# Row maxima of a quad in two shared rows, P·V in pairs of groups, and a later end chain

**Trace summary.** One profiled execution on the slowest core, in us unless ns is written; L12 is line 12 of the kernel. 1 busy time (PEld: TensorE's weight loads), 2 busy tenths in 40 slices (PEclk: granted clock), 3 DMA queues, 4 the chain that ended last, 5 costly groups with the idle time before them and its releaser, 6 DMA issues.

```text
span 457.7 us, 7410 instructions
## 1 busy us (share of the span) xinstructions
PE 316.0 (69%) x2023; PEld 219.4 (48%) x2023; DVE 238.8 (52%) x958; ACT 199.1 (43%) x451; POOL 201.2 (44%) x265
## 2 busy tenths in 40 slices
PE   0567787979898798987888685213986888877000
PEld 0334553654554555545554244202976777766000
DVE  3348765775768467666663103485453434332472
ACT  1314454654556565565536531210642434433341
POOL 9500045542315423154223440323688777776042
PEclk9999898997999699997999756555998999999555
DMA  2711343110566316110200000000111121121611
GB/s 82 176 52 42 87 154 96 40 36 22 185 180 202 82 49 207 50 47 8 66 3 3 0 23 0 24 1 17 51 38 45 51 52 54 53 54 40 189 46 47
DMA packets 29469, 30.39 MB, mean 66 GB/s; under 512 B 4327, under 2 KB 20246, under 8 KB 29430
## 3 DMA queue, kind: packets, MB, share of 16 engines
q1 hardware_dynamic: 26934, 24.82, 19.2%
q0 software_dynamic: 2496, 5.12, 4.2%
HBM read 17.66 MB, written 10.94 MB: 63 GB/s over the span
## 4 chain that ended last, share of the span: by engine, by line
PE 42%; DVE 15%; SPq 13%; issue 10%; POOL 10%; DMA 5%; ACT 4%; POOLq 0%; ACTq 0%; DVEq 0%
PE S L893 7%; PE S L701 7%; PE X L883 6%; PE O L718 6%; PE X L684 5%; SPq L329 5%; DVE junk L1159 3%; SPq L321 2%; POOL rstd_e L429 2%; PE M L728 2%; POOL y_rows L586 2%; POOL probs L581 2%; PE M L758 1%; SPq L353 1%; DMA probs<-h_rows,take_from 1%
## 5 line engine op out<-in xcount | busy, mean ns | idle before, releaser
L1159 DVE CUSTOM_DVE_ANT_0 junk<-X,mask 128x512 f32<-128x512 f32 (+3 forms) x256 | 114.0, 486 | 64.3 <-PE X L684 64.0
L1025 ACT ACTIVATE probs<-S 128x512 f32<-128x512 f32 x160 | 92.8, 599 | 73.1 <-PE S L701 72.9
L460 POOL TENSOR_SCALAR_AFFINE_SELECT probs<-probs 128x512 f32<-128x512 f32 (+1 forms) x80 | 43.5, 545 | 157.8 <-ACT probs L1025 157.8
L701 PE MATMUL S<-qx,kx 128*128 128x512 f32 (+3 forms) x256 | 86.1, 405 | 8.7 <-DMA qx<-max_out 8.7
L684 PE MATMUL X<-kx,qx 128*128 128x512 f32 (+3 forms) x256 | 76.1, 354 | 15.3 <-DVE maxes L1159 7.7
L1071 ACT ACTIVATE probs<-X,cols 128x128 f32<-128x128 f32 x156 | 44.5, 370 | 53.5 <-PE X L883 53.4
L701 PEld LDWEIGHTS S<-qx,kx 128*128 128x128 f32 x256 | 46.1, 211 | 43.9 <-ACT probs L1025 20.2
L684 PEld LDWEIGHTS X<-kx,qx 128*128 128x128 f32 x256 | 50.5, 207 | 27.1 <-DVE maxes L1159 16.0
L718 PE MATMUL O<-probs,v_pad 128*32 128x256 f32 (+3 forms) x512 | 53.4, 498 | 2.9 <-ACT o_spread L978 2.9
L893 PE MATMUL S<-w2s,probs 128*128 x312 | 44.8, 288 | 10.7 <-ACT probs L1071 6.7
L581 POOL DMA_INDIRECT probs<-h_rows,take_from x39 | 38.1, 978 | 25.4 <-DVE put_to L1380 13.8
(11 more groups left out here) (221 smaller groups left out, 379.9 us busy)
## 6 DMA issues: line engine op xcount, KB each, us to landing
kx<-k_rows SPq DMA_DIRECT2D x12, 256.0 KB, 2.7
qx<-q_rows SPq DMA_DIRECT2D x48, 64.0 KB, 2.5
q_rows<-q_out SPq DMA_DIRECT2D x9, 256.0 KB, 3.0
k_rows<-k_out SPq DMA_DIRECT2D x9, 256.0 KB, 3.7
qx<-max_out SPq DMA_DIRECT2D x128, 2.0 KB
w1s<-in_L_ffn_w SPq DMA_DIRECT2D x2, 1024.0 KB, 5.6
w2s<-in_L_ffn_w SPq DMA_DIRECT2D x4, 512.0 KB, 7.8
v_pad<-y_rows SPq DMA_DIRECT2D x8, 256.0 KB, 5.2
```

Source lines behind the costliest of these rows:

```text
L460: pool.affine_select(out=v, in_=v, compare_op=ALU.is_ge, fill=0.0, base=0, pattern=pattern, channel_multiplier=-1).then_inc(masked, 1)
L701: mm = pe.matmul(S[:, (NU * g + u) % 3, col:col + T - P * ch], kx[:, g % RING, ch * P:(ch + 1) * P], qx[:, g % RING, head, ch * P:T], star ...
L1025: act.activation(probs[:, g % 2, u * 512:(u + 1) * 512], S[:, (NU * g + u) % 3], ACT.Exp, scale=SCALE).then_inc(exps, 1)
L1159: dve.tensor_tensor_reduce(out=junk[:, k % 2, 0:width], in0=X[:, f % 3, col:col + width], in1=mask[:, T - width:T], scale=1.0, scalar=LOWE ...
```

**Old kernel.**

| what | before |
|---|---|
| median of 3 runs | 456.23 us (450.65 to 456.88) |
| profiled execution: its time / its span | 459.57 us / 457.7 us |
| TensorE matmul busy | 316.0 us (69%) |
| VectorE, ScalarE, GpSimd busy | 238.8, 199.1, 201.2 us |
| L701 scores, L684 tiles for the maxima, L718 P·V: TensorE busy | 86.1, 76.1, 53.4 us |
| DMAs qx<-max_out | 128 of 2 KB |
| chain that ended last: TensorE, VectorE, SyncE's queue (SPq), issue, GpSimd | 42%, 15%, 13%, 10%, 10% |

**Reference program.**

```python
h = layernorm(x) * (1 + ca) + sa
q, k, v = (split_heads(h @ W + b) for W, b in ((Wq, bq), (Wk, bk), (Wv, bv)))
att = softmax(where(causal, q @ k.T / sqrt(8), -inf))
x = x + ga * (layernorm((att @ v) @ Wo + bo) * gamma + beta)
h = layernorm(x) * (1 + cb) + sb
logits = (h @ gate_w + gate_b) / 0.9
...
x = x + gb * layernorm(sum over the top 2 experts of share * (gelu(h @ w1 + b1) @ w2 + b2))
```

**Patch.** The two rows of the maxima move from rows 24 and 25 of each head to rows 126 and 127 of the whole quad, so that one DMA of 8 KB fills a row for all four heads. kx has its ones in these two rows alone. The fills, which compute the scores before the maxima are known, read rows 0 to 125. The tails of k_rows in DRAM are written by 5 DMAs, before by 2. Groups 0 and 1 of P·V are issued together in step 3, groups 2 and 3 in step 7 (before: steps 1, 3, 5, 7). In the fourth quad the steps of the second half of the end chain move on all engines: on VectorE statistics from 1 to 3, shift from 2 to 5, logits from 8 to 9; on ScalarE normalising from 3 to 6, h2 from 5 to 8; on TensorE the turn from 4 to 7, logits from 7 to 9; on GpSimd both jobs by one slot.

```diff
     HEAD = 32
-    MAX_ROW = 3 * DH
+    TAIL = 3 * DH
+    MAX_ROW = P - 2
...
-            tail_k = k_rows.rearrange("b h r t -> (b h) r t")
+            tail_k = k_rows.rearrange("b (q j) r t -> (b q) j r t", j=4)
             tail_q = q_rows.rearrange("b h r t -> (b h) r t")
             many = (B - 1) * H
-            sp.dma_start(tail_k[:, MAX_ROW:MAX_ROW + 2, :], tails[:, 0:1, :].to_broadcast([many, 2, T])).then_inc(tails_saved, 16)
-            sp.dma_start(tail_k[:, MAX_ROW + 2:HEAD, :], tails[:, 1:2, :].to_broadcast([many, 6, T])).then_inc(tails_saved, 16)
-            sp.dma_start(tail_q[:, MAX_ROW:HEAD, :], tails[:, 1:2, :].to_broadcast([many, 8, T])).then_inc(tails_saved, 16)
+            for j in range(4):
+                n = HEAD - TAIL - (2 if j == 3 else 0)
+                sp.dma_start(tail_k[:, j, TAIL:TAIL + n, :], tails[0:many // 4, 1:2, :].to_broadcast([many // 4, n, T])).then_inc(tails_saved, 16)
+            sp.dma_start(tail_k[:, 3, HEAD - 2:HEAD, :], tails[0:many // 4, 0:1, :].to_broadcast([many // 4, 2, T])).then_inc(tails_saved, 16)
+            sp.dma_start(tail_q[:, TAIL:HEAD, :], tails[:, 1:2, :].to_broadcast([many, HEAD - TAIL, T])).then_inc(tails_saved, 16)
...
             def max_rows(g):
                 sp.wait_ge(max_lo, g + 1)
-                for j in range(4):
-                    for half in range(2):
-                        at = HEAD * j + MAX_ROW + half
-                        sp.dma_start(qx[at:at + 1, g % RING, j, :].bitcast(F32).rearrange("o (t p) -> o t p", p=P),
-                                     max_out[TT * j:TT * (j + 1), g % 2, half, :].bitcast(F32)).then_inc(max_saved[g % 2], 16)
+                for half in range(2):
+                    at = MAX_ROW + half
+                    sp.dma_start(qx[at:at + 1, g % RING, :, :].bitcast(F32).rearrange("o j (t p) -> o (j t) p", p=P),
+                                 max_out[:, g % 2, half, :].bitcast(F32)).then_inc(max_saved[g % 2], 16)
...
-            pool.memset(rows_k[:].rearrange("q (j r i) -> q j r i", j=4, i=DH)[:, :, 3, 0:2], 1.0).then_inc(rows_set, 1)
-            pool.memset(rows_k[:].rearrange("q (j r i) -> q j r i", j=4, i=DH)[:, :, 3, 2:DH], 0.0).then_inc(rows_set, 1)
+            tail_of = rows_k[:].rearrange("q (j r i) -> q j r i", j=4, i=DH)
+            pool.memset(tail_of[:, 0:3, 3, :], 0.0).then_inc(rows_set, 1)
+            pool.memset(tail_of[:, 3, 3, 0:DH - 2], 0.0).then_inc(rows_set, 1)
+            pool.memset(tail_of[:, 3, 3, DH - 2:DH], 1.0).then_inc(rows_set, 1)
...
-                        if q == 3 and n == 0:
+                        if q == 3 and n == 1:
                             inv_sqrt(r_var, vare_e, rstd_e, r_rstd, e)
-                        if q == 3 and n == 3:
+                        if q == 3 and n == 4:
                             h2_rows_of(e)
...
-                    mm = pe.matmul(X[:, f % 3, col:col + P * (tile + 1)], qx[:, r, head, tile * P:(tile + 1) * P], kx[:, r, 0:P * (tile + 1)],
+                    mm = pe.matmul(X[:, f % 3, col:col + P * (tile + 1)], qx[0:MAX_ROW, r, head, tile * P:(tile + 1) * P],
+                                   kx[0:MAX_ROW, r, 0:P * (tile + 1)],
...
-                    pe.wait_ge(max_saved[g % 2], 128 * (g // 2 + 1))
+                    pe.wait_ge(max_saved[g % 2], 32 * (g // 2 + 1))
...
-                    if e >= 0 and u == 4:
+                    if e >= 0 and u == 7:
                         end_turn_x(e, *((max_lo, g + 2) if g + 1 < G else (y_norm, TT * (e + 1))))
-                    if e >= 0 and u == 7:
+                    if e >= 0 and u == 9:
                         end_logits(e)
...
-                    if g > 0 and u % 2 == 1 and u < 9:
+                    if g > 0 and u in (3, 7):
+                        values(g - 1, u // 2 - 1)
                         values(g - 1, u // 2)
...
-                        if q == 3 and u == 3:
+                        if q == 3 and u == 6:
                             r_normalise(e)
-                        if q == 3 and u == 5:
+                        if q == 3 and u == 8:
                             end_h2(e)
...
-                        if q == 3 and u == 1:
+                        if q == 3 and u == 3:
                             r_stats(e)
-                        if q == 3 and u == 2:
+                        if q == 3 and u == 5:
                             shift_of(mv_e, rstd_e, shift_e, r_rstd, r_shift, e)
-                        if q == 3 and u == 8:
+                        if q == 3 and u == 9:
                             add_logits(e)
...
```

More of the change, by code:

```diff
@@ L298, in _ @@
             load_x(0)
-            sp.wait_ge(rows_set, 3)
+            sp.wait_ge(rows_set, 4)
             sp.dma_start(rows_a[COL_C:NA, :], c).then_inc(rows_in, 16)
@@ L375, in _ @@
                     if g % QUADS == 1:
-                        sp.wait_ge(tails_saved, 48)
+                        sp.wait_ge(tails_saved, 96)
                         sp.wait_ge(qk_saved, 96 * (b + 1))
@@ L950, in k_high @@
                 if b == 1:
-                    act.wait_ge(tails_saved, 48)
+                    act.wait_ge(tails_saved, 96)
                 act.activation(k_out[:, 0, :], M[:], ACT.Identity, bias=cols[:, COL_BK:COL_BK + 1]).then_inc(k_hi, 1)
@@ L1165, in max_split @@
                 if g >= 2:
-                    dve.wait_ge(max_saved[g % 2], 128 * (g // 2))
+                    dve.wait_ge(max_saved[g % 2], 32 * (g // 2))
                 turned = M[0:NMAX, 0:P]
```

**Outcome.** Faster: a run takes 4.3% less time than it did.

| kernel | median | ratio to the kernel before, 95% interval |
|---|---|---|
| before, in the same session | 455.69 us (450.65 to 456.88, 4 runs) | |
| changed | 435.01 us (433.20 to 436.87, 4 runs) | 0.957 [0.948, 0.965] |

The account below looks back on a forecast made before the run. TensorE's waits at the head of its program order, with slower matmuls after long waits, were taken to set the pace. Gains 3.8 + 4 - 1 + 7 + 3 + 1 = 17.8 us, less 4 us, gave 442 us, range 432 to 453.

Parts of the forecast that it names:

- new waits: At bank M, as logits end in the last step just before the next batch needs it: 4 us taken off.
- later end chain: In the fourth quad, moved steps cover most of TensorE's waits at the turn of norm_r: 7 of 10.7 us, plus slow matmuls.
- slow matmuls: Score matmuls after the norm_r waits: shorter waits give back about 1 us in each batch, 3 us in all.
- The waits of the scores for the maxima: In the attention after the prologue, 5.3 us of score waits for these DMAs should mostly go: 4 us gained.
- The prologue: Ahead of the attention, where the chain runs through SyncE's queue: six fewer DMA issues for the maxima gain 3.8 us.
- more DMAs for the tails: Extra DMAs writing the tails of k_rows lie off the chain or cost about 1 us.
- P·V in pairs: In the attention, pairing halves the changes between tile shapes; weight loads' 13.5 us wait is mostly hidden: 1 us gained.

**Why the prediction was right in the sum and wrong in its terms.**

The forecast was 442 us in a range of 432 to 453 us, by 17.8 us of gains less 4 us for new waits. The measured 435.01 us lies in the range. No single part makes the gain: by the time of the whole kernel the main cause is the later end chain together with the pairs of P·V. Taken back out of the changed kernel one at a time, they cost 7.9 us (442.95 us) and 7.7 us (442.71 us); taking the packed maxima back out costs 2.3 us (437.34 us). These add up to 17.9 of the 20.7 us. The three were measured in a session in which the kernel before was 1.4 us slower, so each figure may be too large by about as much; for the first two no run overlaps those of the changed kernel (433.20 to 436.87 us), for the packed maxima they touch. In the traces the later end chain is worth 8.4 us in the attention, the packed maxima 6.9 us, of which they lose 5.8 us ahead of it, and the pairs 2.7 us there and 2.4 us behind it.

- **The later end chain** was put at 7 us of waits and 3 us of slow matmuls behind them. It measured 7.9 us undone and 11.6 us alone (444.31 us against a median of 455.88). The mechanism holds. TensorE's waits at the turn of norm_r (the transposes of the end chain's normalised rows) fell from 10.7 to 1.3 us in the attention. In the first two batches that have this turn it waited for VectorE's split of the maxima, which frees bank M and stood in VectorE's order behind the statistics of the end chain; VectorE's own wait there for the residual was 0.77 and 3.19 us before and is 0.20 and 0.73 us after. With the early steps put back alone, the attention stands 6.8 us longer without a matmul and its matmuls take 1.6 us more, so of the two terms the waits came out as forecast and the slow matmuls at about half. The granted clock of the attention was 0.90 in the trace of the kernel before and is 0.96 in the changed one. It is 0.94 with the end chain put back and still 0.96 with either of the other two parts put back.

- **The waits of the scores for the maxima** were to give 4 us, read from 5.3 us of waits behind 80 us. They went from 8.7 us to none; the 5.3 us had left out the longest, 3.25 us at 76.5 us. In the kernel before, the DMAs that ended this longest wait stood in SyncE's order behind a load that waited 4.1 us for a store, and then took eight issues of 0.57 to 0.67 us, 5.0 us in all. Two issues took 1.22 us at the start of the changed kernel. In the attention, packing is worth 6.9 us (first to last scores 197.9 us without it, 191.0 us with it).

- **The prologue is the step that failed.** It was to win 3.8 us by six fewer issues, and to lose about 1 us by more DMAs for the tails. It lost 5.3 us: the first scores start at 54.3 us, before at 49.0. The 3.8 us were read from the chain of waits, which does run through those issues at 43 to 48 us, but on its way to a later quad; the first scores of the kernel before waited only 0.20 us for them:

```profile
48.97 0.50 PE L701 MATMUL S<-qx,kx 128*128 128x512 f32 x1 [0.20 <-DMA qx<-max_out]
```

  And the DMAs for the tails were taken to be off the chain, although the loads that start the first quad stand behind them in the same queue. The chain of the kernel before, followed from the start instead of from 40 us, already runs through them at 9.77 to 11.79 us; its piece for the last of them:

```profile
10.78 1.01 SPq L319
```

  They held the queue until 20.3 us, before until 11.8 us; the other loads between them and those of the first quad took 3.0 us less of it, so the first quad's loads start 5.5 us later. When the four DMAs of zeros read different partitions, the first scores came at 51.1 us, so 3.2 of the 5.3 us came from reading the same 12 partitions four times. This loss is why packing, though it ends 8.7 us of waits, is worth only 2.3 us net.

- **P·V in pairs** was put at 1 us, since the weight loads' wait of 13.5 us seemed hidden beneath matmuls; that term was too small by far, with 7.7 us measured by the medians (4.8 us by the spans). Two groups issued together took 1.71 us in place of 1.06 + 0.85 us, and 0.86 in place of 0.42 + 0.64 us. Over the whole span P·V is busy for 44.6 us with pairs and 51.2 us with single groups. The wait of the weight loads says nothing of it, and stayed (14.8 us over the span before, 15.0 us after). The Trainium skill, TensorEngine Tiling (Array Packing), section Key Properties, says that a change of tiling mode drains TensorE; the 0.20 us that each merged pair saves agrees with that, since a merge leaves out one change to 128*32 tiles and one back. That these changes, and not something else in a merge, cost the 0.20 us was not tested apart. About half of the difference in span arises after the last scores, at a granted clock of 0.57 against 0.83; why the clock differs there is open. What the pairs are worth without the other two parts is open too: alone they took 449.45 us, where the kernel before took 446.85 to 460.11 us.

- **New waits** were put at 4 us, at bank M on the way into the next quad. There is none at that place. The pairs bring others: the scores wait 4.9 us for the exponentials, and the turn of the maxima waits 3.7 us for bank M, in the second and third quad of a batch. The kernel with pairs alone has both (4.5 and 3.7 us); with single groups in the changed kernel 0.2 us of the first is left and none of the second. Single groups in turn wait 3.1 us for o_spread. On balance the pairs add 3.2 us without a matmul (22.05 us against 18.9). That this is close to the 4 us is luck: neither place nor cause was the one that was forecast.

So the total came out near because errors of opposite sign cancelled in part: 4 to 7 us too little for the pairs, and 4 us taken off for new waits that the measured worth of the pairs already holds, against 4.5 us too much for the maxima with their prologue (6.8 us forecast, 2.3 us measured) and 2 us too much for the end chain (10 us and 7.9 us).

**What to carry to other kernels.**

When an engine takes its work in program order, look for the job that blocks it for something slow, and put it later by about as long as it waited; its neighbours behind it gain too. Group matmuls of one tile shape, and judge it by the matmuls' durations side by side (here 0.20 us for each merge), not by the weight loads' idle time. When fewer DMAs replace many, check how the rest of the layout must be written, above all what now stands in front of the first loads, in the same queue.

**What was not expected of the hardware.**

Several DMAs that read the same few partitions held the issuing queue: the six for the tails, five of which read the same 12 partitions, took 10.5 us of it, where before three with as many bytes from 48 partitions took 1.9 us. The DMA rate in 40 equal slices, from 9 to 30 us in the kernel before:

```profile
GB/s 328 345 167 113 186 302 328 318 250 230 226 261 216 180 111 110 105 117 136 148 122 98 101 158 96 76 154 212 310 224 160 31 0 0 0 0 0 0 0 0
```

From 9 to 34 us in the changed kernel:

```profile
GB/s 231 374 158 70 277 325 151 79 75 72 79 72 72 72 75 75 72 75 75 148 187 220 213 167 118 116 133 116 99 58 81 147 178 242 155 158 36 0 0 0
```

Twelve slices in a row, 7.5 us, stay at 72 to 79 GB/s, where the kernel before, once its tails are under way, moves 180 to 328 GB/s in ten slices in a row (11.1 to 16.4 us). The Trainium skill, SBUF — State Buffer, section Door 1: The DMA port swizzle, says that the rate of a DMA depends on how many of the 16 ports its partitions reach; by its table partitions 0 to 11 reach 3. The traces agree as far as they go: with 12 partitions of its own for each DMA of zeros that plateau is gone and the queue comes free 3.2 us earlier, with the same number, shape and bytes of DMAs. But the six still hold it for 7.3 us.

The granted clock fell behind short waits too, and not each time. In the changed kernel, waits of 0.80, 0.29 and 0.94 us from 136 to 145 us are followed by a stretch at a granted clock of 0.53, close to the lower of its two levels (1.2 of 2.4 GHz). Waits of 0.80, 0.29 and 0.33 us in the next batch are followed by one at 1.00, the upper level (columns as above, the clock after POOL):

```profile
145.00:156.00 11.00, 10.91 (x41) 7.61 (x44) 5.20 (x21) 6.67 (x13) 4.62 (x6) 0.53 0.15 48
...
200.00:211.00 11.00, 10.57 (x82) 7.47 (x81) 7.78 (x36) 7.64 (x15) 5.84 (x8) 1.00 0.26 74
```

The same pair of score matmuls took 0.63 us at 147 us and 0.40 us at 134 us, ahead of the fall. The two batches differ in the last wait, 0.94 against 0.33 us; that it makes the difference was not tested.
